# Windowed attention on eight cores: the two masked triangles of a step merged by a predicated copy, P masked at its eviction on VectorE

### What is the reference?

```python
x = x + attn(layernorm(x))          # x: 2 x 8192 x 2048 f32, 16 heads of 128
x = x + ffn(layernorm(x))           # 2048 -> 8192 -> 2048, exact gelu

# attn, after q, k, v = projections and rope on q and k; WIN = 512
scores = einsum('bhnid,bhnjd->bhnij', qb, kw) * scale   # kw: block before and own block
base = (j > i) & (j <= i + WIN)                         # i < 512, j < 1024
valid = n * WIN + (j - WIN) >= 0                        # no block before the first
scores = where(base & valid, scores, -inf)
out = softmax(scores) @ vw
return out @ Wo.T
```

### What was edited?

- Softmax runs over 512 columns: where the mask shows it, the score of the last 128 columns is copied over that of the first 128 by a predicated copy. Exactly one of the two is in the window.
- The exponentials, normalised, are transposed in four pieces in place of five.
- VectorE evicts P in place of ScalarE: a copy of 384 columns, and one multiplication that writes the merged 128 columns twice, by each triangle's mask, as pieces 0 and 4.
- In the steps of the first query block a pass over 512, 384, 256 or 128 columns adds the core's halo value (0 or -1e9) ahead of the predicated copy.
- The masks shrink from 3200 to 384 columns. Scores are still computed over 640 columns.

```diff
-    msk = sb("msk_s", 3200, BF16, 144)
-    sneg = [sb(f"sneg{j}", 640, F32, 150.25 + 2.5 * j) for j in range(2)]
+    msk = sb("msk_s", 384, BF16, 144)
+    hal = sb("hal_s", 1, F32, 145)
+    sneg = [sb(f"sneg{j}", 512, F32, 150.25 + 2.5 * j) for j in range(2)]
...
# TensorE, T
-                        for j in range(5):
+                        for j in range(4):
                             ins = tn.transpose(psT16[:, j * 128:(j + 1) * 128],
                                                pex[i % 4][:, j * 128:(j + 1) * 128], idm[:])
...
# ScalarE
-                    elif ev[0] == "T":
-                        i = ev[1]
-                        gi, qc = divmod(i, 4)
-                        if gi >= 2 and qc == 0:
-                            sc.wait_ge(sem["sO"], gi - 1)
-                        sc.wait_ge(sem["sT"], T_USE[ev] + 1)
-                        sc.copy(pT[gi % 2][:, qc * 640:(qc + 1) * 640], psT16[:, 0:640]
-                                ).then_inc(sem["sTc"], 1)
...
# VectorE, S
                         if qb == 0:
-                            slab = 640 * (qc + 1)
-                            sc_, mk_ = psS[:, 0:640], msk[:, slab:slab + 640]
-                        else:
-                            sc_ = psS[:].rearrange("p (h c) -> p h c", h=2)[:, :, 0:128]
-                            mk_ = msk[:, 0:1024].rearrange("p (h c) -> p h c", h=2)[:, :, 0:128]
-                        v.tensor_tensor(sc_, sc_, mk_, OP.add).then_inc(sem["sMka"], 1)
+                            sh = psS[:, 0:512 - qc * 128]
+                            v.tensor_scalar(sh, sh, hal[:, 0:1], None, OP.add
+                                            ).then_inc(sem["sHm"], 1)
+                            v.wait_ge(sem["sHm"], 8 * u + 4 * hh + qc + 1)
+                        v.copy_predicated(psS[:, 0:128], msk[:, 0:128].bitcast(U16),
+                                          psS[:, 512:640]).then_inc(sem["sMka"], 1)
                         v.wait_ge(sem["sMka"], i + 1)
-                        v.tensor_scalar(sneg[i % 2][:], psS[:, 0:640], -SCALE, 3.0e38,
+                        v.tensor_scalar(sneg[i % 2][:], psS[:, 0:512], -SCALE, 3.0e38,
                                         OP.mult, OP.min, accum_out=mneg[:, i % 8:i % 8 + 1]
                                         ).then_inc(sem["sTtr"], 1)
+                    elif ev[0] == "T":
+                        i = ev[1]
+                        gi, qc = divmod(i, 4)
+                        if gi >= 2 and qc == 0:
+                            v.wait_ge(sem["sO"], gi - 1)
+                        v.wait_ge(sem["sT"], T_USE[ev] + 1)
+                        pt = pT[gi % 2][:, qc * 640:(qc + 1) * 640]
+                        v.tensor_copy(pt[:, 128:512], psT16[:, 128:512])
+                        v.tensor_tensor(
+                            pT[gi % 2][:, qc * 640:qc * 640 + 1024].rearrange(
+                                "p (h c) -> p h c", h=2)[:, :, 0:128],
+                            psT16[:, 0:128].unsqueeze(1).broadcast_to([128, 2, 128]),
+                            msk[:, 128:384].rearrange("p (h c) -> p h c", h=2), OP.mult
+                        ).then_inc(sem["sTc"], 1)
...
# host
+    msk = np.ascontiguousarray(np.concatenate([w <= p, p > w, p <= w], axis=1).astype(BF))
+        hal = np.full((128, 1), NEGM if q == 0 else 0.0, np.float32)
```

More of the change, by code:

```diff
@@ L10 @@
 BF16 = mybir.dt.bfloat16
+U16 = mybir.dt.uint16
 AF = mybir.ActivationFunctionType
@@ L224, in build_nc @@
     tab_in = dram_in("tab", [5, 128, 1024])
-    msk_in = dram_in("msk", [128, 5 * 640], BF16)
+    msk_in = dram_in("msk", [128, 384], BF16)
+    hal_in = dram_in("hal", [128, 1])
     idm_in = dram_in("idm", [128, 128], BF16)
@@ L241, in build_nc @@
     qc_ = [sb(f"qc{j}", 1024, BF16, 136 + 2 * j) for j in range(NQC)]
-    msk = sb("msk_s", 3200, BF16, 144)
-    sneg = [sb(f"sneg{j}", 640, F32, 150.25 + 2.5 * j) for j in range(2)]
-    pex = [sb(f"pex{j}", 640, BF16, 155.25 + 1.25 * j) for j in range(3)] + [sb("pex3", 640, BF16, 206)]
+    msk = sb("msk_s", 384, BF16, 144)
+    hal = sb("hal_s", 1, F32, 145)
+    sneg = [sb(f"sneg{j}", 512, F32, 150.25 + 2.5 * j) for j in range(2)]
+    pex = [sb(f"pex{j}", 512, BF16, 155.25 + 1.25 * j) for j in range(3)] + [sb("pex3", 512, BF16, 206)]
     pT = [sb(f"pT{j}", 3072, BF16, 159 + 5 * j) for j in range(2)]
@@ L289, in bank @@
             return wide[n // 2][:, (n % 2) * 512:(n % 2) * 512 + 512]
-        names = (["sIdm", "sB0", "sMsk", "sSt", "sAl", "sLn", "sLT", "sLda", "sLdb",
+        names = (["sIdm", "sB0", "sMsk", "sHal", "sHm", "sSt", "sAl", "sLn", "sLT", "sLda", "sLdb",
                   "sP", "sVev", "sDrel", "sE2", "sRp", "sKQ", "sS", "sMka", "sTtr", "sE", "sRec",
@@ L369, in _ @@
                         s.wait_ge(sem["sLn"], NT1 - 1)
+                        s.dma_start(hal[:], hal_in).then_inc(sem["sHal"], 16)
                         s.dma_start(msk[:], msk_in).then_inc(sem["sMsk"], 16)
@@ L828, in _ @@
                             v.wait_ge(sem["sMsk"], 16)
+                            v.wait_ge(sem["sHal"], 16)
                             v.wait_ge(sem["sLn"], NT1)
@@ L911, in _host_prep @@
     p = np.arange(128)[:, None]
-    w = np.arange(640)[None, :]
-    std = np.where((w > p) & (w <= p + WIN), 0.0, NEGM).astype(np.float32)
+    w = np.arange(128)[None, :]
+    msk = np.ascontiguousarray(np.concatenate([w <= p, p > w, p <= w], axis=1).astype(BF))
     def per_core_inputs(core):
@@ L934, in per_core_inputs @@
                                    ).reshape(5, 128, 1024)
[L936 to L943, removed]
+        hal = np.full((128, 1), NEGM if q == 0 else 0.0, np.float32)
         return dict(x_ctx=xc, wqkv=wqkv, wo_r=wo_r, w0_r=w0_r, w1_r=w1_r, bias0_t=bias0_t,
-                    bias1_b=bias1_b, tab=tab, msk=np.ascontiguousarray(msk), idm=idm)
+                    bias1_b=bias1_b, tab=tab, msk=msk, hal=hal, idm=idm)
     return [per_core_inputs(c) for c in range(8)]
```

### What does the profiler show before the change?

How to read it: one execution, slowest core, us unless ns; L and a number is a source line. 1 busy time by engine, 2 the same in 40 slices (tenths; PEclk the granted TensorE clock), 3 DMA queues, 4 the chain that set the end, 5 groups by cost and what they waited for, 6 DMA issues and landing times.

```text
span 3096.3 us, 45352 instructions; the slowest of 8 cores (3087.3 to 3096.3 us)
## 1 busy us (share of the span) xinstructions
PE 3037.2 (98%) x17152; PEld 1582.9 (51%) x17152; DVE 964.8 (31%) x2173; ACT 908.7 (29%) x1494; POOL 169.3 (5%) x324
## 2 busy tenths in 40 slices
PE   5999999999999989999999999999999999999999
PEld 3666666666666544444444444444444444444444
DVE  5777767676677754410000001101100000010110
ACT  6766666666666531211111100000011111000000
POOL 0000000000000000000000000000000000000000
PEclk9999999999999999999999999999999999999999
DMA  9523031230324557754444556646644444464663
GB/s 252 140 58 73 30 71 44 57 78 23 71 57 92 144 167 237 248 116 75 76 78 78 116 88 130 133 78 129 129 76 79 77 75 75 77 133 78 128 129 75
DMA packets 90932, 315.25 MB, mean 102 GB/s; under 512 B 10336, under 2 KB 18528, under 8 KB 83168
## 3 DMA queue, kind: packets, MB, share of 16 engines
q0 software_dynamic: 46080, 167.79, 32.6%
q1 hardware_dynamic: 44640, 144.56, 14.1%
HBM read 429.75 MB, written 50.33 MB: 155 GB/s over the span
## 4 chain that ended last, share of the span: by engine, by line
PE 95%; DMA 2%; DVE 2%; issue 1%; ACT 0%; DVEq 0%; SPq 0%; ACTq 0%
PE psA L500 9%; PE psTO L633 7%; PE psA L633 7%; PE psB L633 7%; PE psS L603 7%; PE psB L603 7%; PE psA L603 7%; PE psTO L603 7%; PE psS L633 7%; PE psB L500 7%; PE psB L509 5%; PE psA L509 3%; PE psB L516 3%; PE psA L516 3%; PE psTO L571 3%; PE psTO L550 2%
## 5 line engine op out<-in xcount | busy, mean ns | idle before, releaser
L500 PE MATMUL psA<-ln1T,wr 128*128 128x512 bf16 x1280 | 311.4, 382 | 9.2 <-DVE ln1T L772 9.2
L633 PE MATMUL psB<-wf,g 128*128 128x512 bf16 x1024 | 286.4, 379 | 0.0
L633 PE MATMUL psTO<-wf,g 128*128 128x512 bf16 x1024 | 286.4, 379 | 0.0
L633 PE MATMUL psS<-wf,g 128*128 128x512 bf16 x1024 | 286.3, 379 | 0.0
L633 PE MATMUL psA<-wf,g 128*128 128x512 bf16 x1024 | 286.3, 379 | 0.0
L873 DVE TENSOR_TENSOR yb<-psA,yb 128x512 f32<-128x512 f32 x16 | 11.1, 691 | 766.7 <-PE psA L633 766.7
L873 DVE TENSOR_TENSOR yb<-psS,yb 128x512 f32<-128x512 f32 x16 | 11.1, 691 | 760.0 <-PE psS L633 760.0
L500 PE MATMUL psB<-ln1T,wr 128*128 128x512 bf16 x1024 | 246.8, 379 | 0.0
L717 ACT COPY pT<-psTO 128x640 bf16<-128x640 bf16 x256 | 177.0, 692 | 223.3 <-PE psTO L550 219.7
L331 POOL DMA_DIRECT2D wf<-w_r x256 | 135.1, 529 | 1895.2 <-PE psB L633 399.8
L603 PE MATMUL psA<-l2T,wf 128*128 128x512 bf16 x1024 | 226.2, 379 | 0.0
(11 more groups left out here) (75 smaller groups left out, 3233.7 us busy)
## 6 DMA issues: line engine op xcount, KB each, us to landing
wf<-w_r POOLq DMA_DIRECT2D x256, 512.0 KB, 5.3
wr<-wqkv POOLq DMA_DIRECT2D x48, 512.0 KB, 7.1
xb<-x_ctx SPq DMA_DIRECT2D x20, 1024.0 KB, 11.9
tab<-tab SPq DMA_DIRECT2D x40, 512.0 KB, 3.9
yt<-x_ctx SPq DMA_DIRECT2D x16, 1024.0 KB, 8.3
y_sp<-yt SPq DMA_DIRECT2D x16, 1024.0 KB, 5.3
yb<-y_sp SPq DMA_DIRECT2D x64, 256.0 KB, 11.7
out<-yb SPq DMA_DIRECT2D x64, 256.0 KB, 5.4
```

The lines of the kernel that those rows point to most:

```text
L500: ins = tn.matmul(pb, w[:, i * 128:(i + 1) * 128], ln1T[b][:, i * 512:(i + 1) * 512], start=(i == 0), stop=(i == 15))
L633: ins = tn.matmul(bank(bk), g[n][:, t * 128:(t + 1) * 128], wf[j % WR2][:, (n % 4) * 512:(n % 4 + 1) * 512], start=(n == 0), stop=(n == 63))
```

### How long did it take before?

| | |
|---|---|
| median of 3 runs | 3096.41 us (3095.92 to 3099.93) |
| the profiled execution | 3097.81 us, span 3096.3 us |
| TensorE busy over the span | 3037.2 us (98%) |
| TensorE, VectorE, ScalarE busy, 500 to 700 us | 199.21, 139.81, 127.61 of 200 us |
| TensorE, VectorE, ScalarE busy, 700 to 900 us | 199.21, 138.57, 128.73 of 200 us |
| L841 scale and row maximum, 640 columns, x256 | 825 ns each, VectorE |
| L851 normalisation, 640 columns, x256 | 387 ns each, VectorE |
| L717 P's eviction, 640 columns, x256 | 692 ns each, ScalarE |
| L799 rope's sum, 512 columns | 425 ns each, VectorE |
| who waited for P's eviction on TensorE, 60 to 1150 us | L571 5.7 us in 2 waits, L550 2.8 us in 1 |

### What did the forecast say?

The prediction took the kernel to be bound by TensorE where the change acts: 3096.4 us less 14.3 for transposes plus 32 of waits gives 3114, shaded to 3111 us, range 3086 to 3127.

### Did it help?

Run time went up by 1.4%.

The changed kernel took 3145.06 us as the median of its runs. Its ratio to the kernel before is 1.0138, 95% interval 1.0109 to 1.0166, which on 3096.4 us is 3139 us: slower by 43 us. A fourth execution took 3445.48 us with cores 4 to 7 at a granted clock of 0.89 to 0.90; it counts in the median and not in the ratio. In the profiled execution (3155.24 us) cores 6 and 7 had a granted clock of 0.987 and 0.988 and took 3154 and 3149 us; the other six had 0.996 to 0.998 and took 3126.5 to 3131.7 us. The two remaining executions took 3132.93 and 3134.88 us, so what belongs to the change is rather 37 us.

What follows compares the result with a forecast made beforehand.

Steps and rivals of the forecast that it cites:

- The direction: Whole kernel: slower, given a chance of 0.73; within 0.2% 0.08, faster by over 0.2% 0.19.
- the mechanism: P·V on TensorE waits for a group's fourth eviction of P, which in some steps stands behind rope in VectorE's queue.
- 32 us were forecast: New TensorE waits: about 24 us in 18 waits of P·V, plus about 8 us elsewhere.
- rope's place in the queue: VectorE's queue: in some steps a rope pass of 1.79 us stands ahead of the eviction of P.
- 18 waits: P·V in three of eight groups of the six later units; six with the halo pass; about 24 us together.
- such a wait lasts 1.15 us: TensorE before P·V: about 1.15 us per wait, 0.5 us more in the six with the additional halo pass.
- the chain from the scores to P·V: Normalisation ends at about 2.25 us, then 1.8 us of rope and a 0.75 us eviction: 4.8 us against 3.63.
- the rest of the waits make 8 us: The dense first two units, with VectorE nearly full, and the halo steps should add about 8 us.
- the last 3 us of the forecast: Whole sum: 3114 us shaded to 3111, since the new operations have no row of their own.
- a transpose is worth 0.056 us: TensorE: one of five transposes removed in each of 256 steps, 14.3 us in all, all on the path.
- the shorter softmax and the relieved ScalarE give nothing: Shorter softmax and the 692 ns copy leaving ScalarE: off the path, no gain by themselves.

### Why was the prediction right in direction and wrong in size?

The forecast was 3111 us, 15 us slower, in a range of 3086 to 3127. Measured were 1.0138 times the kernel before (1.0109 to 1.0166), 3139 us. Without the execution that lost time to the clock it is 3134 us, outside the range too. The direction and the mechanism held; the waits were under-sized: 32 us were forecast and 46 came, on core 4.

**The main cause, as measured.** The change put P's eviction into VectorE's in-order queue, where a rope pass of 1.8 us can stand ahead of it, while P·V on TensorE started only 3.6 to 3.7 us after the scores with which that stretch of VectorE's queue begins. P·V now waits 45.3 us in 39 waits for the eviction, where it waited 5.7 us in two. With the eviction back on ScalarE and the rest of the change kept (P's masks left out) the kernel took 0.9968 times the kernel before. With P·V put about 1.9 us later and nothing else altered it took 0.9954 times, without one wait of P·V. With the eviction alone moved to VectorE in the kernel before it took 1.0211 times.

**That rope's place in the queue is what delays it: right.** The forecast named three of eight groups in the six later units, 18 waits. All 18 waits are in the trace, in these groups. Seventeen stand behind a rope pass. The last and longest, 2.07 us, stands behind the output projection's addition and statistics (0.68 and 0.69 us), which take rope's place in the queue there. With rope put behind the eviction and the same work, P·V's waits fell from 45.5 to 19.8 us and the ratio from 1.0138 to 1.0057.

**That such a wait lasts 1.15 us, 24 us for the 18 with half a microsecond more for the halo pass in six of them: too small.** They last 1.22 to 2.07 us, 29 us in all. The step of the sum that failed was the start and the end of the chain from the scores to P·V. VectorE was taken to begin the masking 0.54 us after the scores start, as in one undisturbed step; in a step of the changed kernel (scores at 446.13, masking at 447.15 us) it begins at 1.02 us, as it is still busy with the rope pass and the eviction of the step before. And P·V was taken to start with the end of the eviction; it starts 0.37 us after it. The trace of before showed that hop (ScalarE's copy ended at 593.86, P·V started at 594.22, 0.36 us). The eviction itself went the other way: 0.54 us against an estimate of 0.75. In that step the chain is 5.22 us and not 4.8. The late start is not in all of them: in six of the 18 the masking begins after 0.54 us as assumed, the chain is 4.75 us and the wait 1.22 to 1.26. There the forecast came close by luck, as an eviction taken too long and a hop left out nearly cancel.

**That the rest of the waits make 8 us: too small, and the larger miss.** The other 21 waits of P·V make 16.5 us: 7.7 in the first two units (3.3 of them behind two more rope passes), 4.7 behind steps with the halo pass, 4 elsewhere. The scores wait 10.6 us, against 2.0 before: a term that the forecast did not price. With the 4.7 us that the transposes wait this is 32 us. All waits of the kernel before made 15, so 17 us of it are new, where 8 were forecast. Nor had the last 3 us of the forecast, taken off because the new operations had no measured time, anything behind them; they went the wrong way.

**That a transpose is worth 0.056 us and the five-to-four cut 14.3 us: borne out as far as it can be seen.** Four transposes take 0.22 us from their start to the next matmul's (444.18 to 444.40 us in the changed kernel), five took 0.28. The kernel with the eviction on ScalarE shows 10 us of gain in an interval of 2 to 18 us; its own waits take some of it.

**That the shorter softmax and the relieved ScalarE give nothing: right.** ScalarE's busy time from 500 to 700 us fell from 127.61 to 84.76 of 200 us (core 4), and TensorE's idle time grew.

**Clock.** Some 5 of the 43 us are not the waits'. One of the three executions behind the ratio took 3155 us; two of its cores had a granted clock of 0.81 from 100 to 155 us (core 6 here), before the change acts, and 0.90 in the stretch behind it, where the other cores had 1.00. Whether the change has a part in that is not shown. The other two executions took 3133 and 3135 us.

Core 6 of the changed kernel, windows with the granted clock in the third column from the right:

```profile
100.00:155.00 55.00, 55.00 (x359) 34.08 (x358) 31.11 (x59) 35.70 (x52) 0.00 (x0) 0.81 0.28 80
155.00:300.00 145.00, 138.84 (x913) 84.91 (x911) 103.43 (x315) 59.90 (x128) 3.17 (x6) 0.90 0.24 48
```

### What carries over to other kernels?

Before work is moved to an engine that has time left, look at what stands ahead of it in that engine's queue and at who waits for its result: here a copy that became 0.2 us shorter cost 65 us, with VectorE busy for 74 to 76% of the time. Size such a wait from the crowded step, not from a quiet one, with the lag that the queue carries over and the hop from the last write to the waiting engine (0.36 us here). A start that follows a result by just that hop is a wait, even where the profile lists none. If the move is wanted, give its reader room: P·V half an item later turned 1.4% slower into 0.5% faster.

### What was not expected of the hardware?

- The merged multiplication reads bf16 in PSUM and writes 256 columns in 281 ns, where the addition of 256 f32 columns in PSUM took 430 ns. The Trainium skill (VectorE: DVE Perf Modes, section The perf-mode tier table) gives a tensor_tensor with a PSUM operand the slowest mode whatever its type. The two durations speak against one pace for both; with one size measured, this is not settled here. The copies agree with the page's faster mode: 354 ns for 384 columns and 692 for 1024 are 0.53 ns a column, half of the 1.04 ns of the f32 additions (430 ns for 256 columns, 830 for 640).
- P·V starts 0.36 us after the end of the eviction that it waits for, whether ScalarE or VectorE evicts. In the kernel before this held in 52 of 64 groups (core 0), though the profile lists two waits there: P·V starts mostly 0.44 to 0.55 us after the scores ahead of it, where 640 columns take 0.27 us from start to start. With P·V half an item later it starts 0.22 us after four transposes, with no gap.

```profile
593.17 0.69 ACT L717 COPY pT<-psTO 128x640 bf16<-128x640 bf16 x1
593.67 0.44 PE L540 MATMUL psS<-kc,qc 128*128 128x128 bf16 x3
594.22 1.25 PE L571 MATMUL psTO<-pT,vc 128*128 128x512 bf16 x8
```

These are rows of the kernel before, core 4. The copy ends at 593.86, the scores are through at about 593.94, and P·V starts at 594.22.
